# Attention scores from fp16 halves of the flipped queries and keys, with the flips three steps ahead

## The chip, the cores and the metric

One core of a Trainium2 chip. The metric is the device time of one execution in microseconds, the median of three timed runs. TensorE multiplies, VectorE, ScalarE and GpSimd do elementwise work, SyncE issues transfers. Each engine runs its own instructions in the order in which they are written and waits for others at semaphores.

## The reference

A transformer block with adaptive layer norm: attention in which each head's tokens pick two of four nodes and rotary positions count the members of a node, and then a mixture of experts. B = 4 sequences of 512 tokens, width 128, 16 heads of 64, 4 key heads, fp32. The part that is changed are the scores:

```python
for n in range(K_NODES):
    p = pos[..., n]
    c, s = cos_c[p], sin_c[p]
    qr = q * c + _rotate_half(q) * s
    kr = k * c + _rotate_half(k) * s
    scores = jnp.einsum('bhid,bhjd->bhij', qr, kr) * SCALE
    mk = member[..., n][:, :, None, :]
    scores = jnp.where(causal[None, None] & mk, scores, NEG)
    probs = jax.nn.softmax(scores, axis=-1)
    outs.append(jnp.einsum('bhij,bhjd->bhid', probs, v))
```

## The kernel before

The program goes through the 64 heads (4 sequences of 16 heads) in order, and through the 4 blocks of 128 query tokens of each. One block is a step, k = 4n + s for block s of head n, 256 steps in all. A token's two picked nodes (e = 0, 1) have a score product each, over the causal part alone: 128, 256, 384 and 512 columns for s = 0 to 3. Each engine has its own loop over the steps, in which pieces of work of earlier and later steps stand in a fixed order:

- TensorE: `scores(k)`, `flip(k + 2)` (transposes queries and keys of a block into PSUM), `prob_rows(k - 4)` (transposes the weighed probabilities), in every second head `values` (L1413), at the end of a head `project(n + 3)` (queries and keys of a later head), once in 8 heads `attention_rows` (the output projection). PSUM banks 4 to 6 go round among flips, probability blocks and angle tiles.
- ScalarE: `keep_qk(k + 1)` (L669, brings a flip from PSUM to the tile `QK`), `move_pt` (L678), `weigh_a(k - 2)` (L699), `exponentials(k)` (L690). Once in 8 heads it loads the sine table and works out 8 heads of sines and cosines.
- VectorE: `row_max(k)` (L1019, or L1026 twice where s >= 2), `weigh_b(k - 3)` (L1037: probabilities by coefficient, added to ScalarE's share; it reads two tiles of SBUF), `inverse_sums(k - 1)` (L1032, the reciprocal of the sums), and in steps 0 and 1 of a head `products` (L1008, rotary products of head n + 2 out of PSUM). In 28 of the 64 heads step 2 has two more instructions for an angle tile (L991 and L995).
- GpSimd: `rotate` in four parts a head, one in a step (part 0, two instructions of L465, in step 2; part 1, L470 and L473, in step 3; part 2, L477, and part 3, L481 and L484, in steps 0 and 1 of the next head), `coefficients(k - 1)` (L491, which waits for VectorE's reciprocal), and in step 1 of 48 heads the split of an expert's weights into two fp16 halves (L504 and L506).

The scores are fp32 products of `QK`. The mask is added to them in PSUM by fp16 matmuls of `mring`. The tile `QK` holds two heads (u = n % 2), the two queries and the key (j = 0, 1, 2), and 512 tokens. The weight products elsewhere in the kernel (`three`, L1266) already go by fp16 halves: high times high, high times low, low times high.

## Time and profile before

| | |
|---|---|
| timed runs | 955.78 us median of 3 (954.1 to 958.74) |
| the profiled execution | 954.82 us, span 953.1 us |
| TensorE matmuls | 855.0 us busy, 90% of the span |
| VectorE | 730.4 us, 77% |
| ScalarE | 749.3 us, 79% |
| GpSimd | 598.5 us, 63% |
| chain that ended last | TensorE 63%, VectorE 23%, issue 5%, ScalarE 4%, GpSimd 2% |
| fp32 score matmuls (L1388) | 376.4 us busy in 1024 records, 22% of the chain |

Busy time is the union of an engine's records. Matmuls are pipelined and a record reaches over the start of the next, so the time from one start to the next says what a matmul costs TensorE; an fp32 matmul leaves two records. A releaser is what ended an engine's idle time.

### The profile page before, as it was taken

What the parts mean: (1) busy time and instruction counts of PE and PEld (TensorE: products, weight loads), DVE (VectorE), ACT (ScalarE), POOL (GpSimd) and SP (SyncE); (2) the same over time, 40 slices, a digit from 0 to 9 for tenths busy, and PEclk for the clock granted to TensorE, in tenths of its full rate; (3) what the DMA queues carried; (4) which work ended last, traced back from release to release, by engine and by line L of the source; (5) the groups of instructions that cost most, each with busy time, mean ns of one, the idle gap of its engine ahead of it and who ended that gap; (6) DMA issues with size and microseconds to landing.
All of it is one profiled execution on the core that took longest, in us unless ns stands there. A gap on an engine that the chain in (4) does not pass through costs nothing.

```text
span 953.1 us, 20987 instructions
## 1 busy us (share of the span) xinstructions
PE 855.0 (90%) x6664; PEld 608.8 (64%) x6664; DVE 730.4 (77%) x1803; ACT 749.3 (79%) x2034; POOL 598.5 (63%) x931
## 2 busy tenths in 40 slices
PE   4469989998999899989998999899989999999793
PEld 4456656675667666666666666566666666675693
DVE  6969867876788578857885788678867876777895
ACT  7358898888888888898888888988888886866572
POOL 3357768776866576657665766676547665126493
PEclk9679999999999999999999999999999999999997
DMA  9100000000000010000000000000000000322553
GB/s 204 37 3 19 24 24 24 25 24 24 25 24 25 13 30 25 29 13 25 24 27 21 26 24 24 24 25 19 2 2 2 2 4 2 123 67 88 137 162 118
DMA packets 54284, 36.73 MB, mean 39 GB/s; under 512 B 8384, under 2 KB 53056, under 8 KB 54176
## 3 DMA queue, kind: packets, MB, share of 16 engines
q1 hardware_dynamic: 52960, 32.88, 12.5%
q0 software_dynamic: 1216, 2.51, 0.8%
q8 instruction: 56, 0.92, 0.4%
q14 instruction: 52, 0.43, 0.1%
HBM read 22.23 MB, written 12.36 MB: 36 GB/s over the span
## 4 chain that ended last, share of the span: by engine, by line
PE 63%; DVE 23%; issue 5%; ACT 4%; POOL 2%; DMA 1%; SPq 0%; DVEq 0%; ACTq 0%; POOLq 0%
PE psum L1388 22%; PE psum L1266 9%; PE psum L1413 8%; PE psum L1402 6%; DVE accs L1037 5%; DVE pcs L1008 5%; PE psum L1373 5%; PE psum L1393 3%; PE psum L1438 3%; POOL R L465 2%; DVE psum L1026 2%; PE psum L1375 2%; DVE negmax L1019 2%; ACT probs L690 2%; PE psum L1390 2%
## 5 line engine op out<-in xcount | busy, mean ns | idle before, releaser
L1388 PE MATMUL psum<-QK 128*128 128x128 f32 (+3 forms) x1024 | 376.4, 453 | 0.0
L690 ACT ACTIVATE probs<-psum,negmax 128x128 f32<-128x128 f32 (+3 forms) x512 | 267.2, 530 | 68.3 <-DVE negmax L1026 48.5
L1026 DVE CUSTOM_DVE_ANT_0 psum<-psum,causal 128x384 f32<-128x384 f32 (+1 forms) x256 | 157.1, 634 | 86.9 <-PE psum L1393 86.6
L465 POOL TENSOR_TENSOR R<-pcs 128x512 f32<-128x512 f32 x128 | 175.1, 1390 | 56.6 <-DVE pcs L1008 56.6
L1388 PEld LDWEIGHTS psum<-QK 128*128 128x128 f32 x1024 | 165.5, 193 | 44.7 <-issue 40.9
L491 POOL TENSOR_TENSOR coef<-rden,wslot 128x2 f32<-128x2 f32 x256 | 50.4, 197 | 204.9 <-DVE rden L1032 204.9
L1037 DVE SCALAR_TENSOR_TENSOR accs<-probs,coef,accs 128x128 f32<-128x128 f32 (+3 forms) x256 | 178.0, 695 | 1.0 <-ACT accs L699 1.0
L1008 DVE TENSOR_TENSOR pcs<-psum,arena 128x512 f32<-128x512 f32 x256 | 161.7, 673 | 3.8 <-POOL R L465 2.7
L699 ACT ACTIVATE accs<-probs,coef 128x128 f32<-128x128 f32 (+3 forms) x256 | 148.7, 581 | 16.0 <-POOL coef L491 15.3
L1019 DVE TENSOR_REDUCE negmax<-psum 128x2 f32<-128x256 f32 (+1 forms) x128 | 70.8, 553 | 86.6 <-PE psum L1391 86.2
L1402 PE MATMUL psum<-ident,accs 128*128 128x128 f32 x640 | 115.4, 279 | 23.3 <-ACT QK L669 18.8
L669 ACT ACTIVATE QK<-psum 128x384 f32<-128x384 f32 x256 | 126.7, 495 | 7.9 <-PE psum L1375 7.7
L678 ACT ACTIVATE arena<-psum 128x128 f32<-128x128 f32 (+3 forms) x256 | 115.5, 451 | 0.0
L1373 PE MATMUL psum<-ident,R 128*128 128x128 f32 x512 | 100.8, 279 | 11.3 <-DVE arena L995 10.8
L690 ACT ACTIVATION_READ_ACCUMULATOR probs<-psum,negmax 128x1 f32 x512 | 104.2, 204 | 0.0
L1402 PEld LDWEIGHTS psum<-ident,accs 128*128 128x128 f32 x640 | 73.8, 141 | 43.7 <-issue 39.7
L1373 PEld LDWEIGHTS psum<-ident,R 128*128 128x128 f32 x512 | 60.2, 143 | 61.6 <-issue 55.5
L1393 PE MATMUL psum<-mring 128*128 128x384 f16 (+1 forms) x256 | 90.2, 352 | 0.0
L1413 PE MATMUL psum<-arena,v_b 128*64 128x256 f32 (+3 forms) x512 | 76.0, 439 | 0.7 <-ACT arena L678 0.7
L1375 PE MATMUL psum<-ident,ktoks 128*128 128x128 f32 x256 | 70.5, 275 | 0.0
L470 POOL TENSOR_TENSOR R<-R,code 128x512 f32<-128x512 f32 x64 | 67.2, 1051 | 0.2
L1390 PE MATMUL psum<-mring 128*128 128x128 f16 (+1 forms) x256 | 63.7, 249 | 0.0
(252 smaller groups left out, 1451.0 us busy)
## 6 DMA issues: line engine op xcount, KB each, us to landing
weight_halves<-whl SPq DMA_DIRECT2D x48, 128.0 KB, 2.2
arena<-weight_halves SPq DMA_DIRECT2D x22, 256.0 KB, 3.2
arena<-weight_halves SPq DMA_DIRECT2D x7, 512.0 KB, 6.2
wst<-in_L_ffn_w_up_dram SPq DMA_DIRECT2D x14, 128.0 KB, 2.4
wst<-in_L_ffn_w_gate_dram SPq DMA_DIRECT2D x14, 128.0 KB, 2.4
wst<-in_L_ffn_w_down_dram SPq DMA_DIRECT2D x14, 128.0 KB, 2.4
sorted_rows<-arena SPq DMA_DIRECT2D x1, 1430.0 KB, 11.7
QK<-sorted_rows SPq DMA_DIRECT2D x5, 260.0 KB, 4.1
```

What stands on the lines that cost most here:

```text
L465: pool.tensor_tensor(R[u][:, :, :, 0:3:2, half * HALF:(half + 1) * HALF].rearrange("p t e j f -> p (t e) j f"), halves(pc, half), halves(p ...
L669: act.activation(QK[:, n % 2, :, tb * P:(tb + 1) * P], turn_bank(("t", i))[:, 0:3 * P].rearrange("p (j t) -> p j t", j=3), ACT.Copy, scale ...
L690: act.activation((expB if e else expA)[:, k % (4 if e else 3), 0:w], area, ACT.Exp, scale=1.0 if k % TB < 2 else -1.0, bias=negmax[k % 4][ ...
L699: act.activation(acc[k % 4][:, 0:w], expA[:, k % 3, 0:w], ACT.Copy, scale=coef[k % 4][:, 0:1]).then_inc(S["wa_done"], 1)
L1008: dve.tensor_tensor(dst[:, :, e, :].rearrange("p t (j f) -> p t j f", f=HALF), src, table.unsqueeze(2).to_broadcast([P, TB, 4, HALF]), ALU ...
L1026: dve.tensor_tensor_reduce(score_area(k, e), score_area(k, e), causal[:, T - w:T], -1.0, 3e38, ALU.add, ALU.min, accum_out=negmax[k % 4][: ...
L1037: dve.scalar_tensor_tensor(acc[k % 4][:, 0:w], expB[:, k % 4, 0:w], coef[k % 4][:, 1:2], acc[k % 4][:, 0:w], ALU.mult, ALU.add).then_inc(S ...
L1373: pe.transpose(psT[:, e * P:(e + 1) * P], R[u][:, tb, e, 0:2, :].rearrange("p c d -> p (c d)"), ident[:, :])
L1388: pe.matmul(o, QK[:, u, e, rows], QK[:, u, 2, 0:w], start=True, stop=False)
L1393: mm_ = pe.matmul(o, mring[:, r, 1 + e, rows], mring[:, r, 0, 0:w], start=False, stop=True)
L1402: mm_ = pe.transpose(psPT[:, jb * P:(jb + 1) * P], acc[k % 4][:, jb * P:(jb + 1) * P], ident[:, :])
L1413: mm_ = pe.matmul(dst[u * HD:(u + 1) * HD, jb * P:T], v_b[:, p // 2 % 3, jb, :], accT[:, (2 * p + u) % 3, jb, jb * P:T], start=(jb == 0), ...
```

## The change

`keep_qk` now writes the flipped block in fp32 to a small staging tile `flipped` with two places. GpSimd casts it to fp16 (the upper half, `upper_operands`, last in its step, for block k + 2). VectorE subtracts the upper half from the staged block and writes the rest in fp16 (the lower half, `lower_operands`, first in its step, for block k + 1). `QK` keeps its size and holds both halves. `scores` adds three fp16 products in place of an fp32 one. Flips stand three steps ahead instead of two, and the copy two instead of one. On GpSimd part 3 of the rotation moves from step 1 to step 0, behind part 2, and `kdif` and `kcod` share one tile. To make room `v_b` has two places instead of three, and some early and late tiles lie elsewhere. Semaphores of the prologue are merged (left out below).

```diff
+FLIPS = 3
...
-        kwork = sb("kwork", [P, 2, TB, HD])
-        kdif, kcod = [kwork[:, i, :, :] for i in range(2)]
-        QK = sb("QK", [P, 2, 3, T])
-        QK_flat = QK[:, :, :, :].rearrange("p u j t -> p (u j t)")
+        kwork = sb("kwork", [P, TB, HD])
+        kdif = kcod = kwork
+        QK = sb("QK", [P, 2 * 3 * T])
+        QK_flat = QK[:, :]
+        QK16 = QK_flat.bitcast(F16).rearrange("p (u l j t) -> p u l j t", u=2, l=2, j=3)
+        flipped = sb("flipped", [P, 2, 3, P])
...
-        v_b = sb("v_b", [P, 3, TB, HD])
+        v_b = sb("v_b", [P, 2, TB, HD])
...
-        turns = [("t", 0), ("t", 1)]
+        turns = [("t", i) for i in range(FLIPS)]
         for k in range(STEPS + 2 * TB):
-            if k + 2 < STEPS:
-                turns.append(("t", k + 2))
+            if k + FLIPS < STEPS:
+                turns.append(("t", k + FLIPS))
...
                 elif part == 1:
                     pool.wait_ge(S["add_done"], 2 * n + 2)
+                    if n:
+                        pool.wait_ge(S["k_done"], n)
...
+            def upper_operands(i):
+
+                n, tb = i // TB, i % TB
+                pool.wait_ge(S["t_ev"], i + 1)
+                pool.tensor_copy(QK16[:, n % 2, 0, :, tb * P:(tb + 1) * P], flipped[:, i % 2, :, :]).then_inc(S["t_hi"], 1)
+
             pool.wait_ge(S["codes_done"], 1)
             for part in range(4):
                 rotate(0, part)
+            upper_operands(0)
+            upper_operands(1)
...
-                m, part = (n + 2, s - 2) if s >= 2 else (n + 1, s + 2)
-                if m < NH:
-                    rotate(m, part)
+                m, parts = ((n + 2, (0,)), (n + 2, (1,)), (n + 1, (2, 3)), (n, ()))[(s + 2) % TB]
+                for part in parts:
+                    if m < NH:
+                        rotate(m, part)
                 if k >= 1:
                     coefficients(k - 1)
+                if k + 2 < STEPS:
+                    upper_operands(k + 2)
...
             def keep_qk(i):
-                n, tb = i // TB, i % TB
                 act.wait_ge(S["t_done"], i + 1)
-                act.activation(QK[:, n % 2, :, tb * P:(tb + 1) * P], turn_bank(("t", i))[:, 0:3 * P].rearrange("p (j t) -> p j t", j=3),
+                if i >= 2:
+                    act.wait_ge(S["t_lo"], i - 1)
+                act.activation(flipped[:, i % 2, :, :], turn_bank(("t", i))[:, 0:3 * P].rearrange("p (j t) -> p j t", j=3),
                                ACT.Copy, scale=HD ** -0.25).then_inc(S["t_ev"], 1)
...
             keep_qk(0)
+            keep_qk(1)
             for k in range(STEPS + 2 * TB):
                 n, s = k // TB, k % TB
-                if k + 1 < STEPS:
-                    keep_qk(k + 1)
+                if k + 2 < STEPS:
+                    keep_qk(k + 2)
...
+            def lower_operands(i):
+
+                n, tb = i // TB, i % TB
+                tile = [QK16[:, n % 2, l, :, tb * P:(tb + 1) * P] for l in range(2)]
+                dve.wait_ge(S["t_hi"], i + 1)
+                dve.tensor_tensor(tile[1], flipped[:, i % 2, :, :], tile[0], ALU.subtract).then_inc(S["t_lo"], 1)
+
+            lower_operands(0)
...
             for k in range(STEPS + 3):
                 n, s = k // TB, k % TB
+                if k + 1 < STEPS:
+                    lower_operands(k + 1)
                 if k < STEPS:
                     row_max(k)
...
-                pe.wait_ge(S["t_ev"], k + 1)
+                pe.wait_ge(S["t_lo"], k + 1)
...
-                    pe.matmul(o, QK[:, u, e, rows], QK[:, u, 2, 0:w], start=True, stop=False)
+                    for i, (ql, kl) in enumerate(((0, 0), (0, 1), (1, 0))):
+                        pe.matmul(o, QK16[:, u, ql, e, rows], QK16[:, u, kl, 2, 0:w], start=i == 0, stop=False)
...
-            flip(0)
-            flip(1)
+            for i in range(FLIPS):
+                flip(i)
...
-                if k + 2 < STEPS:
-                    flip(k + 2)
+                if k + FLIPS < STEPS:
+                    flip(k + FLIPS)
```

How this moves instructions on GpSimd, from step 1 of a head (it begins with the split of an expert's weights, `whl`) to the first instructions behind step 3's. `R` are the rotated rows, `coef` the coefficients, `rden` the reciprocals. Before:

```order
L504 CAST whl<-wst 128x256 [waits w_in]
L506 TENSOR_TENSOR whl<-wst,whl 128x256 [waits w_hi]
L481 TENSOR_TENSOR kwork<-ktoks,code 128x256 [waits k2_done]
L484 TENSOR_TENSOR ktoks<-R,kwork 128x4x64 [waits kt_done]
L491 TENSOR_TENSOR coef<-rden,wslot 128x2 [waits rden_done]
L465 TENSOR_TENSOR R<-pcs 128x8x2x32 [waits t_done,prod_done]
L465 TENSOR_TENSOR R<-pcs 128x8x2x32
L491 TENSOR_TENSOR coef<-rden,wslot 128x2 [waits rden_done]
L470 TENSOR_TENSOR R<-R,code 128x8x64 [waits add_done]
L473 TENSOR_TENSOR kwork<-R 128x256
L491 TENSOR_TENSOR coef<-rden,wslot 128x2 [waits rden_done]
```

The same place of the change, where line numbers are higher (L495 is the coefficients, L502 the upper half, L467, L474 and L477 the rotation's parts 0 and 1):

```order
L516 CAST whl<-wst 128x256 [waits w_in]
L518 TENSOR_TENSOR whl<-wst,whl 128x256 [waits w_hi]
L495 TENSOR_TENSOR coef<-rden,wslot 128x2 [waits rden_done]
L502 CAST QK<-flipped 128x3x128 [waits t_ev]
L467 TENSOR_TENSOR R<-pcs 128x8x2x32 [waits t_done,prod_done]
L467 TENSOR_TENSOR R<-pcs 128x8x2x32
L495 TENSOR_TENSOR coef<-rden,wslot 128x2 [waits rden_done]
L502 CAST QK<-flipped 128x3x128 [waits t_ev]
L474 TENSOR_TENSOR R<-R,code 128x8x64 [waits k_done,add_done]
L477 TENSOR_TENSOR kwork<-R 128x256
L495 TENSOR_TENSOR coef<-rden,wslot 128x2 [waits rden_done]
L502 CAST QK<-flipped 128x3x128 [waits t_ev]
```

The rotation's last part has left step 1, and behind each row of coefficients stands a cast of the upper halves.

On VectorE, from the second products of a head's step 1 to the first row maximum of its step 3 (`negmax`), in a head with an angle tile (`arena<-psum`). Before:

```order
L1008 TENSOR_TENSOR pcs<-psum,arena 128x4x128 [waits trig_done,qk_mm]
L1008 TENSOR_TENSOR pcs<-psum,arena 128x4x128
L1026 ISA psum,negmax<-psum,causal 128x384 [waits scores_done]
L1026 ISA negmax 128x1
L1026 ISA psum,negmax<-psum,causal 128x384 [waits scores_done]
L1026 ISA negmax 128x1
L991 COPY arena<-psum 128x8x64 [waits ang_mm]
L1037 SCALAR_TENSOR_TENSOR accs<-probs,coef,accs 128x512 [waits wa_done]
L1032 RECIPROCAL rden<-den 128x2 [waits exp_done]
L995 TENSOR_SCALAR arena<-psum 128x8x64
L1026 ISA psum,negmax<-psum,causal 128x512 [waits scores_done]
```

The same place of the change (L1025 is the products, L1038 the lower half, L1052 the row maximum, L1063 the weighing, L1058 the reciprocal):

```order
L1025 TENSOR_TENSOR pcs<-psum,arena 128x4x128
L1038 TENSOR_TENSOR QK<-flipped,QK 128x3x128 [waits t_hi]
L1052 ISA psum,negmax<-psum,causal 128x384 [waits scores_done]
L1052 ISA negmax 128x1
L1052 ISA psum,negmax<-psum,causal 128x384 [waits scores_done]
L1052 ISA negmax 128x1
L1008 COPY arena<-psum 128x8x64 [waits ang_mm]
L1063 SCALAR_TENSOR_TENSOR accs<-probs,coef,accs 128x512 [waits wa_done]
L1058 RECIPROCAL rden<-den 128x2 [waits exp_done]
L1012 TENSOR_SCALAR arena<-psum 128x8x64
L1038 TENSOR_TENSOR QK<-flipped,QK 128x3x128 [waits t_hi]
L1052 ISA psum,negmax<-psum,causal 128x512 [waits scores_done]
```

A subtraction that waits for GpSimd's cast (`t_hi`) now opens each step, ahead of the row maxima.

## Rows read from the trace of the kernel before

**Rows 1.** Busy us (and instructions) of each engine by stretch, granted clock, DMA.

```profile
core 0: us, PE busy (x) PEld busy (x) DVE busy (x) ACT busy (x) POOL busy (x), PEclk, DMA share, GB/s
75.03:829.55 754.52, 715.08 (x4923) 492.33 (x4921) 579.18 (x1468) 638.46 (x1835) 500.84 (x803) 0.99 0.08 23
756.85:778.67 21.82, 21.48 (x155) 14.62 (x156) 17.01 (x47) 18.94 (x58) 14.67 (x23) 1.00 0.01 2
489.67:518.76 29.09, 26.43 (x175) 19.07 (x176) 19.14 (x48) 24.75 (x61) 15.98 (x27) 0.94 0.07 19
```

**Rows 2.** Instructions in order of time, 400 to 411: start, us, engine, line, operation.

```profile
400.07 0.42 DVE L1019 TENSOR_REDUCE negmax<-psum 128x2 f32<-128x256 f32 x1 [1.24 <-PE psum L1391]
...
400.41 0.48 DVE L1037 SCALAR_TENSOR_TENSOR accs<-probs,coef,accs 128x256 f32<-128x256 f32 x1
...
400.81 0.16 DVE L1032 RECIPROCAL rden<-den 128x2 f32<-128x2 f32 x1
...
400.88 1.27 DVE L1008 TENSOR_TENSOR pcs<-psum,arena 128x512 f32<-128x512 f32 x2
...
401.04 0.20 POOL L491 TENSOR_TENSOR coef<-rden,wslot 128x2 f32<-128x2 f32 x1 [1.36 <-DVE rden L1032]
...
402.07 0.68 DVE L1019 TENSOR_REDUCE negmax<-psum 128x2 f32<-128x512 f32 x1
...
409.65 0.70 DVE L1026 CUSTOM_DVE_ANT_0 psum<-psum,causal 128x512 f32<-128x512 f32 x1 [3.10 <-PE psum L1393]
```

**Rows 3.** The same view, 404 to 408: VectorE and GpSimd side by side.

```profile
404.51 0.55 DVE L1026 CUSTOM_DVE_ANT_0 psum<-psum,causal 128x384 f32<-128x384 f32 x1
404.66 2.95 POOL L465 TENSOR_TENSOR R<-pcs 128x512 f32<-128x512 f32 x2 [0.59 <-DVE pcs L1008]
...
405.50 0.98 DVE L1037 SCALAR_TENSOR_TENSOR accs<-probs,coef,accs 128x512 f32<-128x512 f32 x1
...
406.40 0.15 DVE L1032 RECIPROCAL rden<-den 128x2 f32<-128x2 f32 x1
407.56 0.20 POOL L491 TENSOR_TENSOR coef<-rden,wslot 128x2 f32<-128x2 f32 x1
407.71 1.06 POOL L470 TENSOR_TENSOR R<-R,code 128x512 f32<-128x512 f32 x1
```

**Rows 4.** The same view, TensorE's score matmuls of a step 3.

```profile
408.38 1.02 PE L1388 MATMUL psum<-QK 128*128 128x512 f32 x2
409.24 0.38 PE L1393 MATMUL psum<-mring 128*128 128x512 f16 x1
409.45 1.02 PE L1388 MATMUL psum<-QK 128*128 128x512 f32 x2
```

**Rows 5.** Groups of GpSimd in 8 heads (404.7 to 501.27): busy us, mean ns | idle.

```profile
L470 POOL TENSOR_TENSOR R<-R,code 128x512 f32<-128x512 f32 x8 | 8.4, 1049 | 0.0
L484 POOL TENSOR_TENSOR ktoks<-R,kwork 128x256 f32<-128x256 f32 x8 | 7.5, 934 | 0.6
...
L477 POOL TENSOR_TENSOR ktoks<-kwork,cgap 128x256 f32<-128x256 f32 x8 | 5.0, 622 | 0.0
...
L504 POOL CAST whl<-wst 128x256 f16<-128x256 f32 x8 | 3.2, 398 | 0.0
```

**Rows 6.** L1083, 863 to 881: ns, smallest, median and largest.

```profile
L1083 DVE TENSOR_TENSOR probs<-probs x9: 682/693/693, 863.4 to 880.4; 128x512 f16<-128x512 f32 x9
```

**Rows 7.** Order of time, 57 to 61: GpSimd hands over to VectorE.

```profile
57.61 2.47 POOL L465 TENSOR_TENSOR R<-pcs 128x512 f32<-128x512 f32 x2 [15.20 <-DVE pcs L1008]
...
60.21 1.29 DVE L1008 TENSOR_TENSOR pcs<-psum,arena 128x512 f32<-128x512 f32 x2 [2.75 <-POOL R L465]
```

**Rows 8.** Order of time, 923 to 925: a subtraction under a GpSimd copy.

```profile
923.83 0.62 POOL L550 COPY arena<-arena 128x512 f32 x1
923.96 1.06 DVE L1083 TENSOR_TENSOR probs<-probs 128x512 f16<-128x512 f32 x1
```

**Rows 9.** Busy us by stretch, as in rows 1, around a fall of TensorE's clock.

```profile
507.50:511.00 3.50, 0.88 (x8) 0.61 (x8) 2.21 (x6) 3.49 (x11) 0.77 (x2) 1.00 0.01 4
511.10:514.50 3.40, 3.40 (x24) 3.27 (x22) 0.83 (x4) 2.12 (x7) 0.00 (x0) 0.50 0.00 0
```

More of the change, by code:

```diff
@@ L157, in block_kernel @@
         xn = pcs_flat.rearrange("p (t d) -> p t d", d=DIM)
-        kwork_flat = kwork[:, :, :, :].rearrange("p k t d -> p (k t d)")
-        gcol = [kwork_flat[:, i * P:(i + 1) * P] for i in range(4)]
+        gcol = [acc[0][:, i * P:(i + 1) * P] for i in range(4)]
         lg = accs[:, 2:4, :].rearrange("p g t -> p (g t)")
@@ L208, in block_kernel @@
         zero_rows = trig_flat[:, 4096:4096 + SORTED * ROW].rearrange("p (t c) -> p t c", c=ROW)
-        red_flat = kwork_flat
+        red_flat = ktoks[:, :, :, :, :].rearrange("p u t c d -> p (u t c d)")
         counts, below, first, place = [red_flat[:, i:i + n] for i, n in ((0, E), (8, E), (16, E), (24, NT))]
@@ L228, in block_kernel @@
             gcol_done ga_mm ga_ev hs_hi hs_lo bn_s bn_a var_e std_dev rs_step xn_done xn_a xn_t h_ready zeros_done big_done
-            lg_mm lg_ev rank_s rank_m w_tanh l_mem mem16 sel_a sel_b sel_cp code_p code_e gap_done
+            lg_mm lg_ev rank_s rank_m l_mem mem16 sel_a sel_b sel_cp code_step
             codes_done pos_mm pr_pos row_mm row_ev mk_t mk_ev w_step w_done
             turn_step ang_mm ang_abs trig_done qk_mm prod_done add_done q_done kd_done
-            k2_done kt_done k_done t_done t_ev v_mm v_ev scores_done negmax_done exp_done rden_done coef_done
+            k2_done kt_done k_done t_done t_ev t_hi t_lo v_mm v_ev scores_done negmax_done exp_done rden_done coef_done
             wa_done acc_done pt_done pt_ev pv_done y_ev wo_mm att_done x1_done
@@ L619, in keep_value @@
                 act.wait_ge(S["v_mm"], g + 1)
-                act.activation(v_b[:, g % 3, :, :].rearrange("p t d -> p (t d)"), psM[:, 0:TB * HD], ACT.Copy
+                act.activation(v_b[:, g % 2, :, :].rearrange("p t d -> p (t d)"), psM[:, 0:TB * HD], ACT.Copy
                                ).then_inc(S["v_ev"], 1)
@@ L658, in _ @@
             act.wait_ge(S["w_step"], 3)
-            act.activation(lmax[:, 0, :], lmax[:, 0, :], ACT.Tanh, scale=0.5).then_inc(S["w_tanh"], 1)
-            act.wait_ge(S["w_tanh"], 1)
+            act.activation(lmax[:, 0, :], lmax[:, 0, :], ACT.Tanh, scale=0.5).then_inc(S["w_step"], 1)
+            act.wait_ge(S["w_step"], 4)
             for e in range(2):
@@ L954, in _ @@
                 dve.scalar_tensor_tensor(code[:, :, e], sel[:, :, e, i], -2.0, sel[:, :, e, i + 1], ALU.mult,
-                                         ALU.subtract).then_inc(S["code_p"], 1)
-            dve.wait_ge(S["code_p"], 2)
+                                         ALU.subtract).then_inc(S["code_step"], 1)
+            dve.wait_ge(S["code_step"], 2)
             for e, v in ((0, 0.5), (1, 1.5)):
-                dve.tensor_scalar(code[:, :, e], code[:, :, e], v, None, ALU.add).then_inc(S["code_e"], 1)
-            dve.wait_ge(S["code_e"], 2)
-            dve.tensor_tensor(lmax[:, 1, :], code[:, :, 0], code[:, :, 1], ALU.subtract).then_inc(S["gap_done"], 1)
-            dve.wait_ge(S["gap_done"], 1)
+                dve.tensor_scalar(code[:, :, e], code[:, :, e], v, None, ALU.add).then_inc(S["code_step"], 1)
+            dve.wait_ge(S["code_step"], 4)
+            dve.tensor_tensor(lmax[:, 1, :], code[:, :, 0], code[:, :, 1], ALU.subtract).then_inc(S["code_step"], 1)
+            dve.wait_ge(S["code_step"], 5)
             dve.scalar_tensor_tensor(cgap[:, :], lmax[:, 1, :], 6.0, lmax[:, 1, :], ALU.add, ALU.mult
-                                     ).then_inc(S["gap_done"], 1)
-            dve.wait_ge(S["gap_done"], 2)
+                                     ).then_inc(S["code_step"], 1)
+            dve.wait_ge(S["code_step"], 6)
             dve.tensor_scalar(cgap[:, :], cgap[:, :], 11.0, -1.0 / 6.0, ALU.add, ALU.mult).then_inc(S["codes_done"], 1)
@@ L1412, in values @@
                     for u in range(2):
-                        mm_ = pe.matmul(dst[u * HD:(u + 1) * HD, jb * P:T], v_b[:, p // 2 % 3, jb, :],
+                        mm_ = pe.matmul(dst[u * HD:(u + 1) * HD, jb * P:T], v_b[:, p // 2 % 2, jb, :],
                                         accT[:, (2 * p + u) % 3, jb, jb * P:T], start=(jb == 0), stop=(jb == TB - 1))
```

## The prediction

> **What bounds the kernel now.** I read the engines' totals first, then the stage in which the scores are computed, then the order of time inside one head. The totals (in the table above) put TensorE at 90% of the span, but records of matmuls overlap, so the stage decides. From the first score matmul of the second head (75.03) to the last one (829.55) are 754.5 us for 63 heads, 11.98 us a head [rows 1]. A quiet pair of heads takes 21.82 us, with TensorE recorded busy for 21.48, ScalarE 18.94, VectorE 17.01, GpSimd 14.67: TensorE bounds it. The pair that holds the output projection and the sine tables takes 29.09. So less TensorE work is worth something there, as long as the two engines that take over work, VectorE and GpSimd, keep out of the way.
>
> How these two hang together stands in the order of time [rows 2]. VectorE finishes a reciprocal (400.81, 0.16 long) and GpSimd, which had stood 1.36 us for it, starts the coefficients at 401.04, 0.07 later. They go round once in every step already. GpSimd's next instruction starts before the end of the last one is recorded (407.71 against 407.56 + 0.20, [rows 3]).
>
> **The change, part by part.**
>
> *TensorE.* A 512-column fp32 score matmul takes two passes, 0.86 us from 408.38 to 409.24; an fp16 matmul of 512 columns takes 0.21, from 409.24 to 409.45 [rows 4]. A head has two score products of 128 + 256 + 384 + 512 = 1280 columns, five times 512 in all. Before: 5 x 0.86 = 4.30 us. After, with three fp16 products: 5 x 3 x 0.21 = 3.15. That removes 1.15 us a head, 72 us over 63 heads if TensorE stayed the bound.
>
> *ScalarE.* The same copy out of PSUM goes to another tile: nothing. The third flip ahead gives this copy and GpSimd's a step more; it adds no work.
>
> *GpSimd* gets a cast of 384 columns in each step. A cast of 256 takes 0.398 [rows 5], so one of 384 between 0.40 (all of it fixed) and 0.60 (all of it by the column); I take 0.50. Moving the last part of the keys' rotation (two instructions) from step 1 to step 0 changes no total: 4 x 0.5 = 2.0 us a head are added to 7.3 (half of 14.67).
>
> *VectorE* gets a subtraction of 384 columns in each step, fp16 from an fp32 and an fp16 tile, both in SBUF. The same form with 512 columns has a median of 0.693 undisturbed [rows 6]. A 128-column step is worth about 0.13 (half of the 0.26 that two steps cost between 0.42 and 0.68, [rows 2]), so 0.56 for 384. Records overlap their successor by 0.08 to 0.09 (400.07 + 0.42 against 400.41), so it occupies 0.47: 1.9 us a head on top of 8.5 (half of 17.01). Bounds 0.40 and 0.69.
>
> *A wait that is new.* VectorE's step k+1 begins with the lower half of k+2, which waits for GpSimd's upper half of k+2. That cast is the last thing in GpSimd's step k, queued behind the coefficients of k-1, and these wait for the reciprocal of k-1, which is VectorE's last but one thing in step k. So in each step: reciprocal, 0.07, coefficients 0.20 (0.14 to the start of the next), cast 0.50, handoff 0.13 (an instruction of GpSimd that ends at 60.08 lets VectorE start at 60.21, [rows 7]): 0.84 us. Queued behind the waiting subtraction are the next row maxima, for which ScalarE's exponentials wait, and all that follows on VectorE. In steps 0 and 1 the rotary products (1.19 us) lie between and cover the 0.84. In steps 2 and 3 nothing covers it.
>
> *Contention.* GpSimd and VectorE hinder each other when VectorE reads two SBUF tiles. At 923.96 the same form of subtraction started under a GpSimd copy that ran from 923.83 to 924.45 and took 1.06 instead of 0.69; it ended 0.57 after the copy, so it really began 0.12 before the copy's recorded end [rows 8]. In the score stage the weighing of 512 columns starts at 405.50 under a rotation, occupies 0.90 until 406.40 where 0.66 would follow from the 0.40 of 256 columns and 0.13 a step, and the pair of rotations, 2 x 1.27 undisturbed (the first pair is 2.47 together, [rows 7]), takes 2.95 [rows 3]. The blocked side thus waits for the other's reads, about 0.13 less than the record. The Trainium skill (SBUF — State Buffer, section "Who interferes with whom") says that a VectorE instruction with two SBUF inputs and a GpSimd instruction that reads SBUF lock each other out for the whole instruction; by whole records two blocked subtractions a head would each last 0.14 longer, and the time below would be 1078 instead of 1060. I go by the rows.
>
> After each cast GpSimd starts its next rotation 0.05 before the cast's end, VectorE hears of the cast 0.13 after it: GpSimd wins the reads whenever it has something to run.
>
> **The sum for a head**, steps counted from the real start of the lower half; occupancies from [rows 2, 3]: row maxima 0.34, 0.59, 0.99 (404.51 to 405.50), 1.23 (twice 0.70 less the overlap); weighing 0.40, 0.53, 0.66, 0.27; reciprocal 0.07; products 1.19.
> - Step 0: 0.47 + 0.34 + 0.40 + 0.07 + 1.19 = 2.47. GpSimd meanwhile: two rotations, one of 0.62 pushed back 0.26 by the subtraction's reads, one of 0.93 as it now stands [rows 5], to 1.86; coefficients and cast to 2.44; handoff 2.57. VectorE: 2.57.
> - Step 1: 0.47 + 0.59 + 0.53 + 0.07 + 1.19 = 2.84. GpSimd is done at 2.44. VectorE: 2.84.
> - Step 2: the rotation of 2 x 1.27 can't start before the products of step 1 are done. 0.15 + 1.27 + 1.27 and twice pushed back (0.21 by the subtraction, 0.40 by the weighing) ends at 3.26, 1 us behind the reciprocal (2.28); coefficients and cast to 3.84; handoff 3.97; then the next rotation (1.05, [rows 5]) holds the reads from 3.79 to 4.70. VectorE: 4.64.
> - Step 3: 0.47 + 1.23 + 0.27 + 0.15 = 2.12, then 0.84: 2.96; the next rotation (0.62) holds until 3.26. VectorE: 3.20.
>
> Together 13.25 us. Heads with angle tiles (27 of the 63) have two more VectorE instructions of 0.6 in step 2, of which one pushes the weighing under the second rotation: 0.35 more, 13.60. 36 x 13.25 + 27 x 13.60 = 844. The seven pairs with projection and sine tables now cost 7.3 us beside a quiet one (29.09 - 21.82). TensorE's half of it no longer counts and ScalarE's lies partly under the 2.2 us that VectorE stands in step 2: between 0 and 7.3, I take 2, 14 together. 858 against 754.5: +104, and once +1.3 in front of the first scores (cast, subtraction, two handoffs). The profiled execution took 954.8 (span 953.1 and 1.7 around it), 1 us under the median of the three timed runs. 954.8 + 105 = **1060 us**.
>
> **Rivals.**
> 1. *It pays.* If waits overlap better than I lay them out, the fullest engine bounds: VectorE, 579.18 / 63 = 9.19 [rows 1] + 1.88 = 11.07 a head against 11.98, or 57 us less: **898 us**. For it: TensorE does get free, and ScalarE (18.94 for a pair) has room. Against: it needs the upper halves to be there before VectorE asks, and the order puts the cast behind a reciprocal of the step before. It decides the case if steps 2 and 3 end without VectorE standing, that is if they fall under 2.3 us each.
> 2. *The wait is there, the lock isn't felt.* Step 2 is then 0.15 + 2.54 + 0.55 + 0.13 = 3.37, step 3 2.96, with 2.57 and 2.84: 11.74 a head; with angles (0.3) and 14 us of the pairs 762, 7 more than now, and the 1.3: **963 us**. Against: [rows 3, 8].
> 3. *VectorE gets the reads in front of GpSimd's next rotation*: 3.97 and 2.96 in place of 4.64 and 3.20, 12.34 a head, with angles and pairs 801: **1002 us**. For it: in step 2 the weighing did get in between the two rotations, but it stood waiting when the first ended.
> 4. *TensorE's clock falls.* Its work is at most 21.48 / 2 - 1.15 = 9.6 of 13.25 us. After a stretch in which it was busy 0.88 of 3.5 us it ran 3.4 us at 1.2 GHz (granted 0.50, [rows 9]). One head in five at that clock would need 19.2 us, 6 more than 13.25: 75 us, **1135 us**. Against: idle times of 2 us came before this, and in the new head I find about 1.5 us in a piece. The Trainium skill (TensorE: Matmul & The Clock Gate, section "HAM oscillation — how this bites in real kernels") speaks of gaps that recur and halve the clock each time; in the trace the stage as a whole stands at 0.99 [rows 1], and the gap above is one of its few.
>
> **How the numbers follow.** Chances: the forecast 0.62, with a range of its own of 1020 to 1100 (cast 0.40 or 0.60: -13 or +13; subtraction up to 0.69: +50 at most, 0.40: -15; pairs: -14 to +37); rivals 0.07, 0.12, 0.10, 0.09. The range that leaves out two in ten reaches down to the second rival and up to the forecast's own worst: 960 to 1110. A measurement of this kernel tells about 0.5% from no change, some 5 us: faster 0.08 (rival 1), same 0.05 (the near side of rival 2), slower 0.87.
>
> **What the profile after would show.** Right: score matmuls of 512 columns in fp16 at 0.21 us; VectorE idle in front of the new subtraction, or that instruction lengthened to 0.9 us and more, in steps 2 and 3 and hardly in 0 and 1; GpSimd's coefficients waiting far less than 1.36 us in step 2; TensorE's releaser in front of the scores is the subtraction; the stage at 13 to 14 us a head. Wrong: the subtraction at 0.56 throughout, GpSimd still standing for the reciprocal in every step, a quiet pair under 22 us.

## The result, and the profile after

The changed kernel takes 1089.9 us, median of 8 runs (1088.83 to 1091.67), against 956.07 (8 runs, 954.1 to 958.74) beside it: 1.140 times the time of before, 95% interval 1.138 to 1.141. It is 14% slower. The forecast was 1060 with 1020 to 1100 for its own case.

The engines' totals of the changed kernel:

```profile
span 1090.3 us, 22840 instructions
PE 833.1 (76%) x7176; PEld 593.5 (54%) x7176; DVE 902.1 (83%) x2059; ACT 754.5 (69%) x2034; POOL 764.6 (70%) x1187
DVE 45%; POOL 23%; issue 14%; PE 9%; ACT 6%; DMA 2%; DVEq 0%; SPq 0%; POOLq 0%; ACTq 0%
```

The last line is the chain that ended last. It had TensorE in front with 63%; now VectorE and GpSimd hold 68%, and no engine is full. The stretch from the first score matmul of the second head to the last one, and a quiet pair of heads, in the columns of [rows 1]:

```profile
81.59:965.38 883.79, 690.30 (x5422) 474.99 (x5423) 747.90 (x1723) 643.66 (x1835) 664.65 (x1054) 0.96 0.07 20
885.60:912.66 27.06, 21.38 (x170) 14.48 (x168) 22.19 (x52) 19.27 (x59) 19.72 (x31) 0.94 0.01 2
536.50:538.90 2.40, 1.51 (x12) 1.07 (x13) 2.40 (x6) 2.24 (x8) 2.24 (x5) 1.00 0.00 0
539.10:542.40 3.30, 3.30 (x15) 2.10 (x14) 3.30 (x7) 2.30 (x9) 2.09 (x5) 0.50 0.13 38
```

The stage grew by 129.3 us (754.52 to 883.79); the quiet pair went from 21.82 to 27.06. In front of the stage 6.5 us were added and behind it 1.4. The costliest groups that bear on it (busy us, mean ns | idle of the engine before them, and what ended it):

```profile
L706 ACT ACTIVATE probs<-psum,negmax 128x128 f32<-128x128 f32 (+3 forms) x512 | 265.8, 524 | 221.8 <-DVE negmax L1052 136.7
L1038 DVE TENSOR_TENSOR QK<-flipped,QK 128x384 f16<-128x384 f32 x256 | 214.0, 836 | 117.1 <-POOL QK L502 117.1
L1417 PEld LDWEIGHTS psum<-QK 128*128 128x128 f16 x1536 | 130.3, 102 | 126.1 <-DVE QK L1038 64.2
L495 POOL TENSOR_TENSOR coef<-rden,wslot 128x2 f32<-128x2 f32 x256 | 50.2, 196 | 174.8 <-DVE rden L1058 174.8
L1052 DVE CUSTOM_DVE_ANT_0 psum<-psum,causal 128x384 f32<-128x384 f32 (+1 forms) x256 | 154.0, 639 | 2.5 <-PE psum L1422 2.3
L1045 DVE TENSOR_REDUCE negmax<-psum 128x2 f32<-128x256 f32 (+1 forms) x128 | 69.9, 546 | 15.3 <-PE psum L1420 15.1
L502 POOL CAST QK<-flipped 128x384 f16<-128x384 f32 x256 | 129.0, 504 | 2.2 <-ACT flipped L685 2.1
```

The row maxima of the kernel before, of steps 2 and 3 (L1026) and of steps 0 and 1 (L1019):

```profile
L1026 DVE CUSTOM_DVE_ANT_0 psum<-psum,causal 128x384 f32<-128x384 f32 (+1 forms) x256 | 157.1, 634 | 86.9 <-PE psum L1393 86.6
L1019 DVE TENSOR_REDUCE negmax<-psum 128x2 f32<-128x256 f32 (+1 forms) x128 | 70.8, 553 | 86.6 <-PE psum L1391 86.2
```

VectorE stood 173.5 us in front of the row maxima before, nearly all of it for TensorE, and now stands 17.8: TensorE is no longer late. In its place VectorE stands 117.1 us for the cast (L502), and the subtraction (L1038) has a mean of 836 ns. Both belong together: the wait is in the idle column, the contention in the duration. One head in order of time, from the subtraction that opens a step 2 to the same place in the next head:

```profile
501.04 0.54 DVE L1038 TENSOR_TENSOR QK<-flipped,QK 128x384 f16<-128x384 f32 x1
501.20 3.19 POOL L467 TENSOR_TENSOR R<-pcs 128x512 f32<-128x512 f32 x2 [0.55 <-DVE pcs L1025]
501.70 0.81 PE L1417 MATMUL psum<-QK 128*128 128x512 f16 x3
502.35 0.38 PE L1422 MATMUL psum<-mring 128*128 128x512 f16 x1
502.50 0.76 DVE L1063 SCALAR_TENSOR_TENSOR accs<-probs,coef,accs 128x512 f32<-128x512 f32 x1
503.18 0.15 DVE L1058 RECIPROCAL rden<-den 128x2 f32<-128x2 f32 x1
504.35 0.19 POOL L495 TENSOR_TENSOR coef<-rden,wslot 128x2 f32<-128x2 f32 x1
504.48 0.50 POOL L502 CAST QK<-flipped 128x384 f16<-128x384 f32 x1
504.95 1.05 POOL L474 TENSOR_TENSOR R<-R,code 128x512 f32<-128x512 f32 x1
505.02 1.39 DVE L1038 TENSOR_TENSOR QK<-flipped,QK 128x384 f16<-128x384 f32 x1 [1.69 <-POOL QK L502]
507.86 0.15 DVE L1058 RECIPROCAL rden<-den 128x2 f32<-128x2 f32 x1
508.08 0.20 POOL L495 TENSOR_TENSOR coef<-rden,wslot 128x2 f32<-128x2 f32 x1 [1.09 <-DVE rden L1058]
508.22 0.50 POOL L502 CAST QK<-flipped 128x384 f16<-128x384 f32 x1
508.68 0.62 POOL L481 TENSOR_TENSOR ktoks<-kwork,cgap 128x256 f32<-128x256 f32 x1
508.76 0.96 DVE L1038 TENSOR_TENSOR QK<-flipped,QK 128x384 f16<-128x384 f32 x1 [0.75 <-POOL QK L502]
511.70 0.72 DVE L1038 TENSOR_TENSOR QK<-flipped,QK 128x384 f16<-128x384 f32 x1
514.73 0.54 DVE L1038 TENSOR_TENSOR QK<-flipped,QK 128x384 f16<-128x384 f32 x1
```

In step 2 the rotations (3.19 us for two, started after the products) end 1.1 us behind the end of the reciprocal (503.33), the coefficients and the cast follow, and VectorE stands 1.69. When it may go on, GpSimd has started its next rotation (504.95, 0.07 earlier), and the subtraction takes 1.39 instead of 0.54: 0.85 more under that rotation. In step 3 the round trip itself is seen: reciprocal 507.86, coefficients 508.08, cast 508.22, subtraction 508.76, with 0.75 of standing and 0.42 under the next rotation. Taking 0.54 back from the end of each subtraction, they really begin at 501.04, 505.87, 509.18, 511.88 and 514.73.

### The profile page after: what moved, and what is told of

Its sections match the earlier page's. It is cut to its first block, busy times and chain, and to the rows that moved or that the text cites. A ratio compares the mean times of both kernels' runs of the same rounds, so it can differ in the third digit from the quotient of the medians.

```text
span 1090.3 us, 22840 instructions
## 1 busy us (share of the span) xinstructions
PE 833.1 (76%) x7176; PEld 593.5 (54%) x7176; DVE 902.1 (83%) x2059; ACT 754.5 (69%) x2034; POOL 764.6 (70%) x1187
## 4 chain that ended last, share of the span: by engine, by line
DVE 45%; POOL 23%; issue 14%; PE 9%; ACT 6%; DMA 2%; DVEq 0%; SPq 0%; POOLq 0%; ACTq 0%
DVE pcs L1025 13%; POOL R L467 13%; DVE QK L1038 7%; DVE accs L1063 7%; DVE negmax L1045 6%; DVE psum L1052 6%; PE psum L1294 5%; POOL QK L502 5%; POOL coef L495 2%; ACT arena L657 1%; DVE rden L1058 1%; ACT arena L656 1%; POOL sorted_rows L557 1%; POOL R L474 1%; ACT probs L706 1%
## 5 line engine op out<-in xcount | busy, mean ns | idle before, releaser
L1417 PE MATMUL psum<-QK 128*128 128x128 f16 (+3 forms) x1536 | 306.4, 313 | 42.2 <-DVE QK L1038 41.5
L1038 DVE TENSOR_TENSOR QK<-flipped,QK 128x384 f16<-128x384 f32 x256 | 214.0, 836 | 117.1 <-POOL QK L502 117.1
L467 POOL TENSOR_TENSOR R<-pcs 128x512 f32<-128x512 f32 x128 | 190.7, 1509 | 48.6 <-DVE pcs L1025 48.6
L1417 PEld LDWEIGHTS psum<-QK 128*128 128x128 f16 x1536 | 130.3, 102 | 126.1 <-DVE QK L1038 64.2
L1431 PE MATMUL psum<-ident,accs 128*128 128x128 f32 x640 | 120.1, 288 | 102.4 <-ACT flipped L685 100.6
L495 POOL TENSOR_TENSOR coef<-rden,wslot 128x2 f32<-128x2 f32 x256 | 50.2, 196 | 174.8 <-DVE rden L1058 174.8
L1025 DVE TENSOR_TENSOR pcs<-psum,arena 128x512 f32<-128x512 f32 x256 | 161.5, 670 | 4.7 <-POOL R L467 3.7
L1063 DVE SCALAR_TENSOR_TENSOR accs<-probs,coef,accs 128x128 f32<-128x128 f32 (+3 forms) x256 | 158.3, 618 | 1.0 <-ACT accs L715 1.0
L1052 DVE CUSTOM_DVE_ANT_0 psum<-psum,causal 128x384 f32<-128x384 f32 (+1 forms) x256 | 154.0, 639 | 2.5 <-PE psum L1422 2.3
L1431 PEld LDWEIGHTS psum<-ident,accs 128*128 128x128 f32 x640 | 77.1, 146 | 126.8 <-issue 123.7
L1401 PE MATMUL psum<-ident,R 128*128 128x128 f32 x512 | 106.7, 292 | 49.2 <-DVE arena L1012 20.7
L685 ACT ACTIVATE flipped<-psum 128x384 f32<-128x384 f32 x256 | 125.2, 489 | 8.5 <-PE psum L1403 7.7
L502 POOL CAST QK<-flipped 128x384 f16<-128x384 f32 x256 | 129.0, 504 | 2.2 <-ACT flipped L685 2.1
```

The costliest lines, as they stand in the source:

```text
L467: pool.tensor_tensor(R[u][:, :, :, 0:3:2, half * HALF:(half + 1) * HALF].rearrange("p t e j f -> p (t e) j f"), halves(pc, half), halves(p ...
L502: pool.tensor_copy(QK16[:, n % 2, 0, :, tb * P:(tb + 1) * P], flipped[:, i % 2, :, :]).then_inc(S["t_hi"], 1)
L1025: dve.tensor_tensor(dst[:, :, e, :].rearrange("p t (j f) -> p t j f", f=HALF), src, table.unsqueeze(2).to_broadcast([P, TB, 4, HALF]), ALU ...
L1038: dve.tensor_tensor(tile[1], flipped[:, i % 2, :, :], tile[0], ALU.subtract).then_inc(S["t_lo"], 1)
L1052: dve.tensor_tensor_reduce(score_area(k, e), score_area(k, e), causal[:, T - w:T], -1.0, 3e38, ALU.add, ALU.min, accum_out=negmax[k % 4][: ...
L1063: dve.scalar_tensor_tensor(acc[k % 4][:, 0:w], expB[:, k % 4, 0:w], coef[k % 4][:, 1:2], acc[k % 4][:, 0:w], ALU.mult, ALU.add).then_inc(S ...
```

## The experiments

Three theories stood beside each other. A: VectorE waits for a cast that waits for VectorE's own reciprocal, and the subtraction's second SBUF read is locked out by GpSimd. B: the work added to VectorE and GpSimd fills them, whatever the order. C: TensorE or its clock. The kernel before, on the chips of these runs, took 956.05 to 959.2 us. v3, v4 and v6 were timed four or five times, every other kernel of this section once; the eight runs of the change lie within 0.3%.

**TensorE's part by itself (e4).** ScalarE writes the upper halves from PSUM, and cast and subtraction are gone; three products of upper halves have the same work on TensorE.

```diff
-                    for i, (ql, kl) in enumerate(((0, 0), (0, 1), (1, 0))):
+                    for i, (ql, kl) in enumerate(((0, 0), (0, 0), (0, 0))):
...
-                act.activation(flipped[:, i % 2, :, :], turn_bank(("t", i))[:, 0:3 * P].rearrange("p (j t) -> p j t", j=3),
+                act.activation(QK16[:, n % 2, 0, :, tb * P:(tb + 1) * P], turn_bank(("t", i))[:, 0:3 * P].rearrange("p (j t) -> p j t", j=3),
...
-                    upper_operands(k + 2)
...
-                    lower_operands(k + 1)
```

> TensorE's part of the change alone: ScalarE writes the upper halves straight out of PSUM, the lower halves and both new instructions of GpSimd and VectorE are left out, the three products all read upper halves. Theory A: TensorE gives back up to 1.15 us a head against the kernel before, 72 us at most where it bounds: 885 to 920 us. If fp16 products do not pay here: about 955 us.

Measured: 926.95 us, 31 less than before and 7 above the range that A gave. TensorE's saving is real and worth 3% here; making the halves costs 163 us (1089.9 less 926.95). The other parts of the change, the third flip ahead, the moved rotation and the smaller `v_b`, are all in e4, so they aren't what makes the change slow.

**More work for TensorE (e3).** A fourth product, low times low.

```diff
-                    for i, (ql, kl) in enumerate(((0, 0), (0, 1), (1, 0))):
+                    for i, (ql, kl) in enumerate(((0, 0), (0, 1), (1, 0), (1, 1))):
```

> A fourth fp16 product (low by low) in each score: 1.05 us more TensorE work a head, nothing else moved. Theory A: TensorE has the room, under 1095 us, and its clock falls less often. Theory C (TensorE and its clock bound the new kernel): 63 x 1.05 = 66 us more, 1156 us.

Measured: 1092.09 us. The score matmuls went from 306.4 to 374.1 us of busy time, and the whole took 2 us more. TensorE's work does not set the time: C falls. (For its clock, see the fourth rival below.)

**The cast first (e1).** GpSimd casts at the start of its step, ahead of splits, rotation and coefficients.

```diff
+                if k + 2 < STEPS:
+                    upper_operands(k + 2)
...
                 m, parts = ...
...
                     coefficients(k - 1)
-                if k + 2 < STEPS:
-                    upper_operands(k + 2)
```

> GpSimd casts the upper half first in its step, ahead of the rotation and the coefficients, so that the cast no longer stands behind the reciprocal; all work and all reads stay. Theory A (VectorE waits for a cast that stands behind its own reciprocal, and then for GpSimd's reads): the waits for the cast go, the reads still collide; VectorE's work of 11.07 us a head and four collisions of about 0.3 give 12.3 us a head, about 985 us (905 if no collision were left). Theory B (the added work itself fills VectorE): stays at 1090. Theory C (TensorE's falling clock and its waits): stays at 1090.

Measured: 1051.92 us, 38 less than the change, where A had said 105 less. VectorE's standing went as A says, from 117.1 us to 6.1. Groups of that kernel:

```profile
L1038 DVE TENSOR_TENSOR QK<-flipped,QK 128x384 f16<-128x384 f32 x256 | 213.8, 835 | 6.1 <-POOL QK L502 6.1
L502 POOL CAST QK<-flipped 128x384 f16<-128x384 f32 x256 | 139.2, 544 | 85.6 <-ACT flipped L685 85.1
L495 POOL TENSOR_TENSOR coef<-rden,wslot 128x2 f32<-128x2 f32 x256 | 107.3, 419 | 31.7 <-DVE rden L1058 31.7
```

The subtraction is as long as before, so the collisions stayed. And a new wait came: GpSimd stands 85.1 us for ScalarE's copy, now that the cast asks for it earlier, and the coefficients, which stand behind it, come late (ScalarE waits 111 us for them, 8 in the change). So the move does not take the wait away alone.

**One input instead of two (e2).** The same place, the same wait, a pass of the same size that reads the staged block alone.

```diff
-                dve.tensor_tensor(tile[1], flipped[:, i % 2, :, :], tile[0], ALU.subtract).then_inc(S["t_lo"], 1)
+                dve.tensor_reduce(tile[1], flipped[:, i % 2, :, :].unsqueeze(3), AX_X, ALU.max).then_inc(S["t_lo"], 1)
```

> The lower half is written by a VectorE pass of the same 384 columns that reads only the staged block (the subtraction is left out, so the lower halves hold the whole values); it still waits for the cast. Theory A: the round trip of 0.84 us stays, the collisions of this instruction go: 11.7 to 12.0 us a head, 963 to 985 us, and the pass lasts 0.55 us in every step. If the wait for the cast were all: 1090. Theory B (the added work itself): 1090, as the pass is as long. Theory C: 1090.

Measured: 1030.49 us, 59 less. The pass takes 0.55 us in every step, under a rotation too (842.04, under the one that starts at 841.96): the lengthening belongs to the second SBUF input. What kept it above the 963 to 985 shows in step 2 of a quiet head of this kernel, in order of time:

```profile
838.00 0.55 DVE L1038 TENSOR_REDUCE QK<-flipped 128x384 f16<-128x384 f32 x1
838.16 2.50 POOL L467 TENSOR_TENSOR R<-pcs 128x512 f32<-128x512 f32 x2 [0.55 <-DVE pcs L1025]
839.45 1.76 DVE L1063 SCALAR_TENSOR_TENSOR accs<-probs,coef,accs 128x512 f32<-128x512 f32 x1
841.13 0.15 DVE L1058 RECIPROCAL rden<-den 128x2 f32<-128x2 f32 x1
841.96 1.05 POOL L474 TENSOR_TENSOR R<-R,code 128x512 f32<-128x512 f32 x1
842.04 0.55 DVE L1038 TENSOR_REDUCE QK<-flipped 128x384 f16<-128x384 f32 x1 [0.75 <-POOL QK L502]
```

The weighing, with two SBUF inputs, comes just as the first rotation ends (838.16 + 1.25) and finds the second already reading. It takes 1.76; in the changed kernel (502.50) it stood ready 0.2 us before the first rotation ended and took 0.76. Part of the cost moved from the subtraction to its neighbour.

**Both (e5).** e1's and e2's edits together.

> GpSimd's cast stands first in its step (as in e1) and VectorE's pass for the lower half reads one tile instead of two (as in e2; the subtraction is left out). The work on each engine stays that of the change. Alone the two gave 38 and 59 us. A (round trip behind VectorE's own reciprocal, and reads that exclude each other, are the whole loss): both away, 915 to 960, under the kernel before or level with it; a plain sum of the two gains would be 992. B (the added work fills VectorE): no better than the better of the two, 1030. C (TensorE or its clock): 1030 or more too.

Measured: 1006.5 us, 14 above the plain sum (992) and far from A's 915 to 960; B's 1030 is missed too. With e1's new wait in it (GpSimd stands 107 us for ScalarE's copy), this kernel says little about A.

**The wait away without a new order (e6, e7).** VectorE's pass waits for ScalarE's copy, TensorE's scores for both halves; GpSimd is left as it is. ScalarE now waits for the cast before it fills a staging place again. e6 has the pass of one input, e7 a subtraction of a tile of zeros.

```diff
-                dve.wait_ge(S["t_hi"], i + 1)
+                dve.wait_ge(S["t_ev"], i + 1)
...
                     act.wait_ge(S["t_lo"], i - 1)
+                    act.wait_ge(S["t_hi"], i - 1)
...
                 pe.wait_ge(S["t_lo"], k + 1)
+                pe.wait_ge(S["t_hi"], k + 1)
```

> GpSimd's order as in the change. VectorE's pass for the lower half reads the staged tile alone (the subtraction is left out, as in e2) and waits for ScalarE's copy, no more for GpSimd's cast; TensorE's scores wait for both halves. Work on each engine as in the change. With the change (wait, two inputs: 1090), e2 (wait, one input: 1030) and e7 it makes a square. A (VectorE's wait and the reads are the loss): 920 to 965. If the cast is simply made too late for the scores (whoever waits for it): TensorE waits in its place, 1000 or more. B (the added work): 1030 or more.

> As e6, but the pass is a subtraction with two SBUF inputs, of a tile of zeros in place of the upper half (so the lower half is left out here too): the reads may collide, nothing waits for the cast on VectorE. A: collisions alone, the 59 us that e2 gave back on top of e6, 980 to 1030. If the wait alone decides, level with e6; if the collisions follow only from the wait (the subtraction starts just as GpSimd starts its next instruction), also near e6, under 975.

Measured, with the change and e2 as the other corners:

| | waits for the cast | does not |
|---|---|---|
| two SBUF inputs | 1089.9 | 1022.28 (e7) |
| one SBUF input | 1030.49 (e2) | 985.48 (e6) |

The wait costs 45 to 68 us, the second input 37 to 59, both together 104. That is A's mechanism, in both its parts, and e7 lies where A had put it. But e6 is still 26 us above before and 58 above e4, where A had said 920 to 965. Its quiet pair, in the columns of [rows 1], and its weighing:

```profile
788.59:811.67 23.08, 19.74 (x161) 13.74 (x161) 22.58 (x54) 19.00 (x58) 17.41 (x30) 0.93 0.01 3
L1064 DVE SCALAR_TENSOR_TENSOR accs<-probs,coef,accs 128x128 f32<-128x128 f32 (+3 forms) x256 | 209.0, 817 | 1.0 <-ACT accs L716 1.0
```

VectorE is busy for 22.58 of 23.08 us: it is full here, with 11.3 a head against the 10.9 at which TensorE bounded the pair before. (From 75 to 860 us, about the whole stage, it is busy 92%; TensorE had 95% before.) That is 2.8 a head more than VectorE had in the quiet pair before. 1.9 of it is the added pass. The rest is mostly the weighing, which waits longer for GpSimd's reads: 0.817 a piece over the whole kernel, 0.695 before, which makes 31 us more in all. So what remains in e6 lies on VectorE, in part as B says, by the added work, and in part by the same exclusion as in A, now on the weighing. No run separates the two, and e6 lies under the 1030 that B had said.

**Versions that might win.** In v5 only the subtraction's place is changed, to behind the row maxima. In v3 ScalarE writes the upper half straight from PSUM and VectorE makes the lower half from the same bank, so that GpSimd has nothing to do with it; v4 places the lower half earlier, ahead of the row maxima, and v6 the upper half too, between the two exponentials. In these three TensorE's `values` also stands ahead of `prob_rows` instead of behind it. v1b lets VectorE write the upper half from PSUM and GpSimd subtract.

From the edits, against the change (shortened where dots stand; v4 and v6 have v3's lines too):

```diff
 v3
-                dve.tensor_tensor(tile[1], flipped[:, i % 2, :, :], tile[0], ALU.subtract)...
+                dve.scalar_tensor_tensor(tile[1], turn_bank(("t", i))[...], HD ** -0.25, tile[0], ALU.mult, ALU.subtract)...
 v4
-                if k + 1 < STEPS:
-                    lower_operands(k + 1)
+                if k + 2 < STEPS:
+                    lower_operands(k + 2)
                 if k < STEPS:
                     row_max(k)
 v6
                 for e in range(2):
+                    if e == 1 and k + 3 < STEPS:
+                        keep_qk(k + 3)
...
-                if k + 2 < STEPS:
-                    keep_qk(k + 2)
```

> The change with one move, nothing left out: VectorE's subtraction for the next block stands behind the row maxima of its step in place of ahead of them, so these cover the wait for the cast (0.34 to 1.23 us). A: the waits in front of it (117 us) mostly go, the collisions stay, and TensorE gets the lower half later, by 0.3 to 1.2 us: 1020 to 1070. If TensorE's scores then wait for it more than is gained: 1090 to 1150. B: 1090.

> A version that computes all of it: ScalarE writes the upper half as fp16 straight from PSUM, VectorE makes the lower half from the same PSUM bank less the upper half (one SBUF input), nothing is left for GpSimd, nothing is staged in SBUF. VectorE's added work is as large as in the change. A: no wait for GpSimd and no second SBUF read, so 920 to 965. B (VectorE's added work itself is the loss): 1030 or more. C: 1030 or more. If the PSUM bank, now held until VectorE has read it, is what binds, 970 to 1020 with TensorE's flips waiting for the lower half.

> The jobs are swapped: VectorE makes the upper half out of PSUM (no SBUF input), GpSimd subtracts (two SBUF inputs, 384 columns, about 0.7 us in place of the cast's 0.50), in the place where the cast stood. VectorE no longer waits for GpSimd; TensorE does. The work is complete. A: 940 to 1000, because the lower half, though late, is asked for two steps on; B: 1060 or more, since VectorE's and GpSimd's added work is as large as in the change.

> As v3 (lower half from PSUM, nothing left out), but VectorE takes it at the start of its step, ahead of the row maxima. In v3 TensorE's transposes of the weights waited 206 us for the PSUM bank that VectorE released behind its row maxima, and the next scores stood behind them. If that is v3's loss: 925 to 975, with VectorE near 11.1 us a head. If VectorE's added work is the loss (B): 1060 or more.

> As v4, nothing left out, but ScalarE makes the upper half a step earlier, between the two exponentials of a step, where it used to wait for VectorE's maxima. In v4 VectorE stood 109 us in all for that copy (0.36 and 0.97 us in two of a head's four steps). A (only the order of in-order engines is still in the way): these 1.3 us a head go, 950 to 990. If VectorE's added work holds, whoever waits (B): 1030 or more. If the copy now delays the second exponential and with it the rest: 1000 to 1050.

| | us | VectorE busy | largest new wait, us |
|---|---|---|---|
| v5 | 1082.73 | 958.1 | TensorE's loads for the subtraction, 215.5 |
| v3 | 1103.52 (1.149 to 1.155 times before) | 852.2 | TensorE's transposes for the PSUM bank, 205.6 |
| v1b | 1080.56 | 881.1 | VectorE for ScalarE's copy, 129.1 |
| v4 | 1045.92 (1.085 to 1.098) | 870.6 | TensorE for the bank 137.8, VectorE for ScalarE 108.8 |
| v6 | 996.2 (1.040 to 1.043) | 863.1 | TensorE for the bank 76.0, VectorE for ScalarE 48.0 |

In v3 the wait that ends in front of TensorE's transposes, and in v6 what is left of it:

```profile
L1428 PE MATMUL psum<-ident,accs 128*128 128x128 f32 x640 | 119.3, 285 | 206.8 <-DVE QK L1033 205.6
```
```profile
L1429 PE MATMUL psum<-ident,accs 128*128 128x128 f32 x640 | 118.7, 284 | 76.8 <-DVE QK L1034 76.0
L1034 DVE SCALAR_TENSOR_TENSOR QK<-psum,QK 128x384 f16<-128x384 f32 x256 | 139.7, 546 | 48.4 <-ACT QK L680 48.0
```

No contention is left in v3 on the pass itself (0.55 us throughout) and GpSimd is out of it, and yet it is the slowest of all: the PSUM bank comes free only behind VectorE's row maxima, the transposes stand for the bank, the next scores behind the transposes, and the next row maxima wait for these scores (194 us). It is the case that its expectation named last, and dearer than the 970 to 1020 given there. v4 and v6, the same work in another order, give back 58 and 107 us; v4 lies between the ranges of A and B, v6 just above that of A. In v5 VectorE's wait for the cast goes (117.1 to 12.8 us), and TensorE waits for the lower half in its place. The collisions stay and spread: the subtraction is as long as in the change, the weighing longer (834 ns for 618), and VectorE is busy longer than in any other kernel here.

```profile
L1038 DVE TENSOR_TENSOR QK<-flipped,QK 128x384 f16<-128x384 f32 x256 | 215.1, 840 | 12.8 <-POOL QK L502 12.8
L1063 DVE SCALAR_TENSOR_TENSOR accs<-probs,coef,accs 128x128 f32<-128x128 f32 (+3 forms) x256 | 213.5, 834 | 1.0 <-ACT accs L715 1.0
```

In v1b VectorE waits for ScalarE instead: the upper half may read the bank only after ScalarE's copy. The times of v3 and v1b alone would fit B (1030 and 1060 or more), but VectorE is not full in them: it is busy for 77% and 82% of the span. No version came under the kernel before, and v6, the best that computes all of it, is 4.1% above.

## Why the prediction was right, and where its sizes were off

The step by step sum stood against the measured steps of the head shown above (501.04 to 514.73):

| step | predicted | measured |
|---|---|---|
| 2 | 4.64 | 4.83 |
| 3 | 3.20 | 3.31 |
| 0 | 2.57 | 2.70 |
| 1 | 2.84 | 2.85 |
| sum | 13.25 | 13.69 |

- *TensorE's saving*: three fp16 products of 512 columns take 0.65 us (501.70 to 502.35) where one fp32 product took 0.86: right, and of no use here: alone (e4) it gives 31 of the 72 us that it could, and in the change TensorE takes a fourth product for 2 us (e3).
- *Cast 0.50, subtraction 0.56*: 0.504 and 0.54.
- *The wait and where it is covered*: right. VectorE stands in front of the subtraction that ends step 2 and the one that ends step 3, and not in the two covered by the products.
- *GpSimd wins the reads*: right for the subtraction in the head shown and in most heads (the third rival, below, has the others). Its order was the forecast's: 3.79 to 4.70 for the next rotation in step 2, in fact 3.91 to 4.83. GpSimd's chain lay 0.1 later than summed: the rotations took 3.19 from 0.16 on, where 3.11 from 0.15 was laid out. With 0.01 to 0.13 in the other steps the head shown is 0.44 longer than its sum; it holds the split of an expert's weights, for which nothing was summed, and a quiet head without it (27.06 / 2 = 13.53) is 0.28 longer.
- *A slip in the sum*: it lets GpSimd's rotations hold the reads until 4.70 in step 2 and 3.26 in step 3, and books 4.64 and 3.20 for VectorE without a reason. With 4.70 and 3.26 the head is 13.37, and the time some 8 us longer. (The terms for the end of the rotations in step 2 add up to 3.30, not 3.26.)
- *Angle heads* take 0.28 more instead of 0.35. Over all heads without projection and sine tables, the trace has some 16 us more than 13.25 and 13.60 give.
- *Pairs with projection and sine tables*: guessed at 2 us each, 14 together. In the trace eight heads are long, 15.5 to 17.3 us between two subtractions a head apart, and together 28 us over 13.25 each: some 14 more than given. The last head, which counts only to its last scores, and the ends of the stage take some 5 back.
- *The start*: 1.3 was given for it and 6.5 came. The cast for block 2 stands, in the first head, behind the last five instructions of the rotation that GpSimd has to do first, and nothing had been summed for that. In order of time, after:

```profile
69.19 1.05 POOL L474 TENSOR_TENSOR R<-R,code 128x512 f32<-128x512 f32 x1
...
72.47 0.72 POOL L488 TENSOR_TENSOR ktoks<-R,kwork 128x256 f32<-128x256 f32 x1
73.14 0.50 POOL L502 CAST QK<-flipped 128x384 f16<-128x384 f32 x1
73.67 0.56 DVE L1038 TENSOR_TENSOR QK<-flipped,QK 128x384 f16<-128x384 f32 x1 [3.14 <-POOL QK L502]
```

Stage 25 (129.3 against 104), start 5.2 and end 1.4 are the 32 us between the 105 of the forecast and the 137 by which the span grew (1090.3 - 953.1). No step failed; the sizes were 23% short, and nearly all of them short in the same direction, so the time did not come out near by errors that cancel.

The rivals: *1, it pays*, was out of reach twice over. Its 11.07 us a head (a mean of all heads; 10.4 in a quiet pair, 8.5 + 1.9) needs neither wait nor collision, and e6, which has neither on the new pass, has 11.54 in its quiet pair, where the weighing of 512 columns takes 1.77 us. *2, the wait without the lock*, is e2: 1030 instead of 963. Its step 2 was to take 3.37 and takes 4.04 (838.00 to 842.04); the lock on the weighing had been left out of that sum. *3, VectorE first at the reads*, did not happen in the head shown: at 505.02 GpSimd's rotation, 0.07 ahead, kept them. But it did in 12 heads, those from 131.66 to 300.32 us, in which GpSimd splits rows of another tile ahead of that rotation. There the subtraction comes (135.65) during a cast of 0.30 us (135.55), stands ready when it ends, and takes 0.61. Step 2 then lasts 4.05 us (4.34 with an angle tile), near the rival's 3.97, but step 3 lasts 3.70 and not 2.96: the rotation, pushed back, holds up the next cast, and VectorE stands 1.14 us for it instead of 0.75. Such a head takes 13.30 where its like takes 13.69, so winning the reads in step 2 alone gives back 0.4 us of the 0.85 that the collision cost. *4, the clock*: it did fall, at 0.50 for 3.3 us after a stretch of 2.4 in which TensorE was busy 1.51 us at 1.00, and the stage's mean is 0.96 where it was 0.99; 8% of the stage, some 71 us by these means, ran at 1.2 GHz. So the forecast's ground against a fall, TensorE standing only some 1.5 us in a piece, did not keep it away. But it cost nothing: the head from 387.23 to 400.91, with a fall in it (mean clock 0.88), takes 13.68 us, and the next one, without (1.00), 13.70. The Trainium skill (TensorE: Matmul & The Clock Gate, section "HAM oscillation — how this bites in real kernels") warns of gaps that recur and bring the slow clock back each time; in this trace the gaps recur in every head, and the clock fell 22 times in 63 heads.

What was argued in the forecast and is now shown: the wait for the cast and the second input of the pass are 104 of the 163 us that the halves cost. What it did not have: that 58 remain when both are gone (e6), more than the 31 that TensorE gives back, so that mending these two alone would not have made it pay. Whether GpSimd could make the lower halves for less was not tried beyond v1b.

## What to carry to other kernels

Before work is taken off the fullest engine, add up what its helpers then need in the same stretch: here TensorE gave back 3%, and the 1.9 us a head added to VectorE, with the collisions of its neighbour, took more than that even without the wait (e6). Where a helper's result is made on one engine from another's, follow the ring: what does the producer wait for, and does that stand behind the consumer in its own order? Every placement tried here, v1b to v6, left a wait on another engine of the ring, so look at the whole ring and not at the one wait.
